# Earlier transposes, one more kept weight quarter, reordered start and split last stores in a fused fp32 conditional-layer kernel

## The chip, the cores and the metric

The kernel runs on one NeuronCore of one Trainium2 chip, so one span and one granted clock are recorded. The metric is the device time in microseconds (us) of one execution. Three runs of the kernel before took 1902.2, 1904.27 and 1903.6 us; their median is 1903.6 us.

## The reference, cut to what matters

The input `x` has 32 samples of 128 rows by 2048 columns in fp32. Layer 0 is a small conditional network with a residual: each sample picks one of eight session matrices, masks its channels, and adds the result to `x`. Layer 1 is a dense product with a 2048 by 2048 matrix, a low-rank part whose two experts are picked per row, and a second residual.

```python
xm = x * cmask[:, :, None]                       # layer 0
h = gelu(einsum('bct,bch->bht', xm, W_sess[ids]) + b_sess[ids][:, :, None])
x = x + (einsum('bht,hs->bst', h, W2) + b2[None, :, None]) * tmask[:, None, :]
base = einsum('btd,od->bto', x, W)               # layer 1
logits = einsum('btd,ed->bte', x, Wr) + one_hot(ids) * 5.0
gates = softmax over the two largest logits, scattered back to 8 experts
x = x + base + 2.0 * einsum('bter,bte,eor->bto', einsum('btd,erd->bter', x, A), gates, B)
```

## The kernel before, in words

**Split arithmetic.** Every fp32 operand of a matmul is split into a head (the value rounded to the TensorE format fp32r) and a rest. A product is three matmuls: head by head, head by rest, rest by head (lines 1265 to 1267). ScalarE (ACT) makes heads, VectorE (DVE) makes rests.

**Groups and tiles.** The samples go in 8 groups of four. Layer 1 of a group is a list of tiles; each is one 128 by 512 piece of the weights against two pairs of samples, six matmuls of 128x512. Group 0 has 136 tiles in the plain block order (`FIRST_STAGES`, line 58), groups 1 to 7 have 120 each (`STAGES`, line 64) by Winograd's scheme with seven block products, whose weight sums T1 to T4 are built and stored to DRAM during group 0 (`make_sums`, line 934; 17 builds, each a 1 MB load and a 1 MB store). Weight quarters of the plain matrix are B11, B12, B21, B22; the identity of the residual is added to B11 and B22. In group 0, B21 is used by stage 2 (tiles 32 to 47) and by stage 7 (tiles 84 to 99); in the later groups by stage 0 (tiles 0 to 15).

**Weight tiles come in two ways.** A split tile is loaded raw (256 KB, line 619) into one of 6 `raw` slots and split by ACT (line 812) and DVE (`rest`, line 920, called from line 1033) into one of 7 `right` slots, five tiles before its use (`AHEAD`). A kept tile was split once, stored to `right_kept` (512 KB, line 622), and is later loaded whole (512 KB, line 630). `KEPT` (line 116) lists the tiles of groups 1 to 7 that are kept: of stage 0 the even ones, 60 in all. `is_split_tile` (line 120) says which tiles are split: 120 in group 0, 104 in group 1, 60 in each later group. `all_stored` (line 336) lists which splits are stored.

**Layer 0 as quads.** One sample by 512 columns is a quad; 16 quads are a group. Its chain is: head and rest of `x` (lines 776, 922), the hidden product (PE), gelu (783), head and rest of the activation (791, 1012), the output product into `spare_ps`, the copy `delta` with its bias (798), the mask (1021), and the residual add (line 928, where `x1_ready` is told). Then the quad is transposed into `x1t`. For the first 28 quads the transpose is four TensorE matmuls (line 1310, which wait for `x1_ready`) and a copy by ACT (804) or, for the first three, by DVE (1059); later ones are transposed by DVE (1051).

**What sets the order.** Each engine runs a list written out by hand, one body step per tile (line 397 for SP, 859 ACT, 1142 DVE, 1397 PE). A quad that starts at step s has its output product after tile s+6, its mask and residual in DVE's step s+8, and its turn on PE after the tile given by `pe_turning_step` (line 156): s+10, pushed on while the output product of another quad is within one tile of it. That gives s+10 for six of quads 4 to 27 and s+11 to s+13 for the rest. ACT's copy follows one step later. SP issues every DMA of the program in one queue and in program order, six tiles ahead of PE (`SP_AHEAD`), so a wait on SP holds back all that follows. The load of a whole new row of `x` (1 MB, line 589) follows nine steps after the turn of the last quad of the row whose place it takes (line 477).

**The start** (lines 888 to 908 for ACT, 1218 to 1247 for DVE, 1410 to 1425 for PE): four quads of layer 0 run before the first tile. Tile 0 needs the left slice made from the transposes of quads 0 and 1 (`left_heads`, `left_rests`).

**The end**: the last two blocks of output, `c22` and `c21`, are stored by `store` (line 646), each as two DMAs of 512 KB after its last eviction (line 1068).

Of the kernel before, what the change touches and what calls it, by code (L numbers as in the profile page):

```python
# [22 lines left out]
PAIR = GROUP // 2  # L23
GROUPS = BATCH // GROUP
CHUNK = 512
CHUNKS = DIM // CHUNK
QUADS = GROUP * CHUNKS
# [3 lines left out]
DMA = 16  # L31
# [22 lines left out]
B11, B12, B22, B21 = 0, 1, 2, 3  # L54
# [50 lines left out]
def is_identity_tile(entry):  # L105
    _, _, source, quarter, k, j, *_ = entry
    return source == "B" and quarter in (B11, B22) and k // (CHUNK // P) == j
# [5 lines left out]

KEPT = [n for n, entry in enumerate(TILES) if (is_identity_tile(entry) if entry[8] in (1, 4) else n % 2 == 0)]
KEPT_AT = {key_of(TILES[n]): i for i, n in enumerate(sorted(KEPT))}


def is_split_tile(g, n):  # L120

    if g == 0:
        return n < N_FIRST // 2 or not is_identity_tile(FIRST_TILES[n])
    return not is_identity_tile(TILES[n]) if g == 1 else n not in KEPT


def slices_of(tiles):
# [27 lines left out]

def pe_turning_step(q):

    if q < START_QUADS:
        return q - 1
    n = EARLY_STEPS[q] + 10  # L160
    while any(n - 1 <= step + 6 <= n + 1 for step in EARLY_STEPS.values()):
        n += 1
    return n
# [12 lines left out]
def build(nc, x, ids, channels, lengths, sess, w2, b2, side_t, w4, bt, out):  # L176
    ctx = ExitStack()
    with ctx:
# [133 lines left out]
        def is_last(g):  # L312
            return known(g, GROUPS - 1)
# [16 lines left out]
        def is_split(g, n):  # L330
# [3 lines left out]
        all_splits = [at for at in all_tiles if is_split(*at)]  # L334
        split_numbers = {at: i for i, at in enumerate(all_splits)}
        all_stored = [(g, n) for g, n in all_splits
                      if (g == 0 and n < N_FIRST // 2 and is_identity_tile(FIRST_TILES[n])) or (g == 1 and n in KEPT)]
        stored_at = {key_of(tiles(g)[n]): (g, n) for g, n in all_stored}

        def split_no(g, n):  # L340
# [68 lines left out]
        def wait_evicted(engine, g, i, t, j):  # L409

            who = ends(g)[i][1]
            mine = sum(e[1] == who for e in ends(g)[:i])
            engine.wait_ge(act_evicted if who == "act" else ve_evicted,
                           4 * (ends_before(g, (who,)) + mine) + 2 * j + t + 1)
# [169 lines left out]
        def _(sp):  # L584
# [61 lines left out]
            def store(g, i):  # L646

                _, who, name, _ = ends(g)[i]
                place, half = area[name], name in ("c21", "c22")
                first = HALF if name in ("c12", "c22") else 0  # L650
                if first:
                    samples = [out[bass.ds(GROUP * g + PAIR * half + t, 1), :, first:first + HALF]
                               .rearrange("a s d -> (a s) d") for t in range(PAIR)]
                else:
                    pairs = out.rearrange("(n a) s d -> n a s d", a=PAIR)
                    samples = [pairs[bass.ds(GROUP // PAIR * g + half, 1), t, :, 0:HALF]
                               .rearrange("a s d -> (a s) d") for t in range(PAIR)]
                wait_evicted(sp, g, i, 1, 1)
                for t in range(PAIR):
                    sp.dma_start(samples[t], acc[:, place, t]).then_inc(stored[name], DMA)  # L660
# [93 lines left out]
                for group, i in stores_at(GROUPS - 1, n):  # L754
                    store(group, i)
            for name in area:
                sp.wait_ge(stored[name], PAIR * DMA * GROUPS)

        @block.gpsimd
        def _(pool):  # L760
# [6 lines left out]
        def _(sc):  # L767
# [46 lines left out]
            def left_heads(g, m):  # L814
                name, pair, _ = slices(g)[m]
                if m >= X_SLOTS:
                    sc.wait_ge(w_used, tile_no(g, last_tile_of_slice(g, m - X_SLOTS)) + 1)
                elif not known(g, 0):
                    before = 0 if known(g, 1) else 2
                    last_use = last_tile_of_slice(before, len(slices(before)) + m - X_SLOTS)  # L820
                    sc.wait_ge(w_used, tile_no(g - 1, last_use) + 1)
                if known(g, 0):
                    early = {"A11": 2, "A12": 6, "A21": 14, "A22": 16}[name]
                    sc.wait_ge(x1t_ready, early + 2 * (name in ("A11", "A12") and pair >= KPAIRS // 2))
                elif name in ("A11", "A12"):
                    sc.wait_ge(x1t_ready, quad_no(g, QUADS // 2))
                elif name in ("A21", "A22"):
                    sc.wait_ge(x1t_ready, quad_no(g, QUADS))
                else:
                    summed = {"S1": s1_ready, "S2": s2_ready, "S3": s3_ready, "S4": s4_ready}[name]  # L830
                    sc.wait_ge(summed, KPAIRS * (g - 1) + pair + 1)
                nc.scalar.copy(left[:, m % X_SLOTS, 0], quarter_of(name, pair)).then_inc(left_hi_ready, 1)  # L832
# [59 lines left out]
            for q in range(START_QUADS):  # L892
                for h in range(HALVES):
                    gelu(0, q, h, layer0_ps[h])
                act_heads(0, q, 0)
                if q == 1:
                    sc.wait_ge(w2_loaded, 2 * DMA)
                if q > 0:
                    delta_out(0, q - 1, spare_ps)
                if q + 2 <= START_QUADS:  # L900
                    x_heads(0, q + 2)
                if 0 < q <= 2:
                    right_heads(0, q - 1)
            left_heads(0, 0)
            sc.wait_ge(side_loaded, DMA)
            side_heads(0)
            delta_out(0, START_QUADS - 1, spare_ps)
# [10 lines left out]
        def _(ve):  # L918
# [81 lines left out]
            def act_head(g, q, h):  # L1000
                number = quad_no(g, q)
                ve.wait_ge(act_ready, HALVES * number + h + 1)
                if not (known(g, 0) and q < 1):
                    ve.wait_ge(delta_summed, number)
                nc.vector.tensor_copy(act_hi[:, h, :], act[:, h, :]).then_inc(act_hi_ready[h], 1)

            def act_rests(g, q, h):
                number = quad_no(g, q)
                if not (known(g, 0) and q < 1):
                    ve.wait_ge(delta_summed, number)  # L1010
                ve.wait_ge(act_hi_ready[h], number + 1)
                rest(act_lo[:, h, :], act[:, h, :], act_hi[:, h, :]).then_inc(act_lo_ready, 1)
# [11 lines left out]
            def add_identity(g, n):  # L1024
                k = tiles(g)[n][4]
                at = k % (CHUNK // P) * P
                piece = raw[:, raw_slot(g, n), at:at + P]
                ve.wait_ge(raw_loaded[raw_slot(g, n)], DMA * raw_loads(g, n))
                nc.vector.tensor_tensor(piece, piece, ident[:], ALU.add).then_inc(diag_ready, 1)
# [5 lines left out]
            def left_rests(g, m):  # L1035
                name, pair, _ = slices(g)[m]
                ve.wait_ge(left_hi_ready, slice_no(g, m) + 1)
                rest(left[:, m % X_SLOTS, 1], quarter_of(name, pair), left[:, m % X_SLOTS, 0]).then_inc(left_ready, 1)
# [16 lines left out]
            def copy_turned(q):  # L1055

                ve.wait_ge(quad_turned, q + 1)
                c, t = place_of(0, q)
                nc.vector.tensor_copy(x1t[:, c, t * CHUNK:(t + 1) * CHUNK], main_ps[q][:]).then_inc(x1t_ready, 1)  # L1059
# [61 lines left out]
            def side_rests(chunk):  # L1121
                at = slice(KH // 2 * chunk, KH // 2 * (chunk + 1))
                ve.wait_ge(side_hi_ready, chunk + 1)
                rest(side[:, at, 1], side_raw.rearrange("p (k n) -> p k n", n=SIDE)[:, at], side[:, at, 0]
                     ).then_inc(side_ready, 1)
# [92 lines left out]
            for q in range(START_QUADS):  # L1218
                if 0 < q <= 2:
                    add_identity(0, q - 1)  # L1220
                act_head(0, q, 1)
                for h in range(HALVES):
                    act_rests(0, q, h)
                if q + 2 <= START_QUADS:
                    x_rests(0, q + 2)
                if q == 0:
                    ve.wait_ge(consts_loaded, 2 * DMA)
                    for t in range(CHUNKS):
                        nc.vector.tensor_scalar(length_left[:, :, t], lengths_all[:], float(t * CHUNK), None,
                                                ALU.subtract).then_inc(table_step, 1)  # L1230
                    ve.wait_ge(table_step, 3 + CHUNKS)
                else:
                    mask(0, q - 1)
                    residual(0, q - 1)
                if 0 < q <= 2:
                    right_rests(0, q - 1)
                if q >= 2:
                    copy_turned(q - 2)
            left_rests(0, 0)
            mask(0, START_QUADS - 1)  # L1240
            residual(0, START_QUADS - 1)
            side_rests(0)
            copy_turned(2)
            for n in range(2):
                for to in splits_at(0, n):
# [222 lines left out]
```

## Time and profile before

| what | value |
|---|---|
| median of three runs | 1903.6 us (1902.2 to 1904.27) |
| the profiled execution | 1908.08 us |
| its span, first to last instruction | 1906.3 us |
| mean granted TensorE clock | 0.995 |
| DMA, read and written | 499.57 MB, mean 262 GB/s |

The profiled execution is one more run, 4.5 us above the median. Rows below are from it; times are us from the start of its span. An engine's idle time stands in square brackets with the instruction that ended it. "PE" is TensorE's matmuls, "SPq" the sequencer that issues the DMAs.

### The profile page before, as it was taken

The numbers are of one execution on the slowest core, as the hardware profiler recorded it, in microseconds if no ns is written. First come the engines' busy times: TensorE is split into PE (matmuls) and PEld (weight loads), VectorE is DVE, ScalarE is ACT, GpSimd is POOL, SyncE is SP. The second block draws the span as 40 slices with busy tenths as digits, with TensorE's granted clock in tenths as the row PEclk, the third lists the DMA queues.
The fourth block names the chain that finished last, engine by engine and source line by source line (L and its number), as shares of the span: only waits on it lengthen the run. The fifth ranks groups of instructions, "written<-read, shape, count | busy, mean of one in ns | idle before, by whom it ended". The sixth has DMA issues, their size and how long they took to land. (4 is left out here: it accounts for less than half of the span.)

```text
span 1906.3 us, 26328 instructions
## 1 busy us (share of the span) xinstructions
PE 1859.7 (98%) x8592; PEld 1531.3 (80%) x8592; DVE 1571.2 (82%) x3065; ACT 997.4 (52%) x1741; POOL 0.9 (0%) x6
## 2 busy tenths in 40 slices
PE   6999999999999999999999999999999999999998
PEld 4787787887878888788888888888888888888887
DVE  6899777899899888889789897898888888887534
ACT  5666465656654555445554455545554455543332
POOL 0000000000000000000000000000000000000000
PEclk8999999999999999999999999999999999999999
DMA  6898978878788678676677776786767867868886
GB/s 209 280 321 304 351 276 289 299 235 300 245 308 324 211 240 284 234 266 222 229 277 257 260 227 225 267 295 221 241 233 241 296 211 239 284 213 273 271 284 239
DMA packets 174216, 499.57 MB, mean 262 GB/s; under 512 B 19842, under 2 KB 24066, under 8 KB 165890
## 3 DMA queue, kind: packets, MB, share of 16 engines
q1 hardware_dynamic: 174082, 497.91, 76.8%
q8 instruction: 69, 1.13, 0.2%
q14 instruction: 65, 0.53, 0.1%
HBM read 415.52 MB, written 82.31 MB: 261 GB/s over the span
## 5 line engine op out<-in xcount | busy, mean ns | idle before, releaser
L1265 PE MATMUL main_ps<-right,left 128*128 128x512 f32 x1824 | 731.8, 401 | 15.6 <-DMA right<-right_kept 7.1
L1267 PE MATMUL main_ps<-right,left 128*128 128x512 f32 x1824 | 715.4, 392 | 0.0
L1266 PE MATMUL main_ps<-right,left 128*128 128x512 f32 x1824 | 713.5, 391 | 0.0
L812 ACT CAST right<-raw 128x512 fp32r<-128x512 f32 x584 | 358.3, 620 | 402.8 <-PE main_ps L1267 343.3
L920 DVE TENSOR_TENSOR right<-raw,right 128x512 fp32r<-128x512 f32 x584 | 397.0, 686 | 141.0 <-ACT right L812 139.6
L1265 PEld LDWEIGHTS main_ps<-right,left 128*128 128x128 f32 x1824 | 343.6, 188 | 82.9 <-DMA right<-right_kept 8.8
L1267 PEld LDWEIGHTS main_ps<-right,left 128*128 128x128 f32 x1824 | 343.2, 188 | 76.2
L1266 PEld LDWEIGHTS main_ps<-right,left 128*128 128x128 f32 x1824 | 344.6, 189 | 64.1
L1051 DVE STREAM_TRANSPOSE x1t<-rows 32x256 f32<-32x256 f32 x800 | 348.6, 436 | 12.9
L920 DVE TENSOR_TENSOR act_lo<-act,act_hi 128x512 fp32r<-128x512 f32 x256 | 175.5, 687 | 70.8 <-ACT act_hi L791 66.6
L783 ACT ACTIVATE act<-layer_ps,sess_raw 128x512 f32<-128x512 f32 x256 | 175.8, 687 | 51.0 <-PE layer_ps L1267 49.7
L798 ACT ACTIVATE delta<-layer_ps,b_col 128x512 f32<-128x512 f32 x98 | 67.4, 688 | 257.6 <-PE layer_ps L1267 257.5
L1021 DVE SCALAR_TENSOR_TENSOR masked<-iota,length_left,delta 128x512 f32<-128x512 f32 x128 | 95.8, 749 | 75.5 <-ACT delta L798 75.1
L791 ACT CAST act_hi<-act 128x512 fp32r<-128x512 f32 x226 | 140.4, 621 | 31.1 <-PE spare_ps L1267 11.0
L1265 PE MATMUL layer_ps<-x_hi,sess_hi 128*128 128x512 f32 x256 | 102.6, 401 | 12.3 <-DVE x_lo L920 10.2
L1068 DVE TENSOR_TENSOR acc<-acc,main_ps 128x512 f32<-128x512 f32 x156 | 99.5, 679 | 3.6 <-PE main_ps L1267 3.4
L1266 PE MATMUL layer_ps<-x_lo,sess_hi 128*128 128x512 f32 x256 | 102.1, 399 | 0.0
L1267 PE MATMUL layer_ps<-x_hi,sess_lo 128*128 128x512 f32 x256 | 101.8, 398 | 0.0
L920 DVE TENSOR_TENSOR left<-x1t,left 128x512 fp32r<-128x512 f32 x144 | 98.4, 683 | 0.7 <-ACT left L832 0.7
L832 ACT CAST left<-x1t 128x512 fp32r<-128x512 f32 x144 | 88.9, 618 | 4.3 <-DVE x1t L1059 4.3
L928 DVE TENSOR_TENSOR rows<-rows,masked 128x512 f32<-128x512 f32 x124 | 85.1, 686 | 1.4
L776 ACT CAST x_hi<-rows 128x512 fp32r<-128x512 f32 x124 | 76.8, 619 | 16.3 <-DMA rows<-x 16.3
(101 smaller groups left out, 1913.0 us busy)
## 6 DMA issues: line engine op xcount, KB each, us to landing
right<-right_kept SPq DMA_DIRECT2D x392, 512.0 KB, 4.7
raw<-w SPq DMA_DIRECT2D x288, 256.0 KB, 5.0
raw<-right_sums SPq DMA_DIRECT2D x256, 256.0 KB, 4.4
out<-acc SPq DMA_DIRECT2D x64, 512.0 KB, 7.3
right_kept<-right SPq DMA_DIRECT2D x60, 512.0 KB, 4.2
rows<-x SPq DMA_DIRECT2D x29, 1024.0 KB, 7.4
sums<-w SPq DMA_DIRECT2D x16, 1024.0 KB, 6.7
right_sums<-sums SPq DMA_DIRECT2D x16, 1024.0 KB, 6.9
```

The lines of the kernel that those rows point to most:

```text
L783: nc.scalar.activation(act[:, h, :], bank[:], ACT.Gelu, bias=sess_raw[:, place_of(g, q)[0] % 2, HID + h:HID + h + 1]).then_inc(act_ready, 1)
L791: nc.scalar.copy(act_hi[:, h, :], act[:, h, :]).then_inc(act_hi_ready[h], 1)
L812: nc.scalar.copy(right[:, slot_of(g, n), 0], raw[:, raw_slot(g, n)]).then_inc(w_hi_ready, 1)
L832: nc.scalar.copy(left[:, m % X_SLOTS, 0], quarter_of(name, pair)).then_inc(left_hi_ready, 1)
L920: return nc.vector.tensor_tensor(out_, whole, head.bitcast(F32), ALU.subtract)
L928: nc.vector.tensor_tensor(piece_of(g, q), piece_of(g, q), masked[:], ALU.add).then_inc(x1_ready, 1)
L1021: nc.vector.scalar_tensor_tensor(out=masked[:], in0=iota[:], scalar=left_, in1=delta[:], op0=ALU.is_lt, op1=ALU.mult).then_inc(masked_read ...
L1051: turned = nc.vector.transpose(to[:, :, i * BLOCK:(i + 1) * BLOCK], source[:, :, j:j + BLOCK])
L1068: nc.vector.tensor_tensor(to, to, bank(t, j)[:], ALU.add).then_inc(ve_evicted, 1)
L1265: nc.tensor.matmul(out_, left_hi, right_hi, start=start, stop=False, skip_group_check=resumed)
L1266: nc.tensor.matmul(out_, left_hi, right_lo, start=False, stop=False, skip_group_check=resumed)
L1267: return nc.tensor.matmul(out_, left_lo, right_hi, start=False, stop=stop, skip_group_check=resumed)
```

## The change

It has five parts. (1) `pe_turning_step` takes s+9 in place of s+10, and not below 122 for quads 26 and 27: 18 of the 24 quads that it places move, 12 of them by four tiles and 6 by one; quads 4, 9, 11, 13, 14 and 26 stay. With the turn move ACT's copy and SP's row load. (2) All 16 tiles of stage 0 are kept, not 8; group 0's tiles 84 to 99 are stored when they are split there, and group 1 loads them. Splits per group are then 120, 88 and 52 from group 2 on. (3) In the start, DVE copies the transposes of quads 0 and 1 ahead of the last quad's activation, and the left slice's head on ACT and rest on DVE come before the copy and mask of quad 2. (4) `side_rests(0)` moves ahead of the mask of quad 3. (5) The last group's `c22` and `c21` are stored in two halves of columns each, four DMAs of 256 KB, the first two as soon as the first half is evicted.

```diff
-KEPT = [n for n, entry in enumerate(TILES) if (is_identity_tile(entry) if entry[8] in (1, 4) else n % 2 == 0)]
+KEPT = [n for n, entry in enumerate(TILES) if entry[8] == 0 or
+        (is_identity_tile(entry) if entry[8] in (1, 4) else n % 2 == 0)]
...
-    return not is_identity_tile(TILES[n]) if g == 1 else n not in KEPT
+    return not is_identity_tile(TILES[n]) and TILES[n][8] != 0 if g == 1 else n not in KEPT
...
-    n = EARLY_STEPS[q] + 10
+    n = max(EARLY_STEPS[q] + 9, 122 if q >= 2 * QUADS - 6 else 0)
...
-                      if (g == 0 and n < N_FIRST // 2 and is_identity_tile(FIRST_TILES[n])) or (g == 1 and n in KEPT)]
+                      if (g == 0 and n < N_FIRST // 2 and is_identity_tile(FIRST_TILES[n])) or (g == 1 and n in KEPT)
+                      or (g == 0 and n >= N_FIRST // 2 and FIRST_TILES[n][2:4] == ("B", B21))]
...
+                if is_last(g) and half:
+                    for j in range(2):
+                        at = slice(j * CHUNK, (j + 1) * CHUNK)
+                        wait_evicted(sp, g, i, 1, j)
+                        for t in range(PAIR):
+                            sp.dma_start(samples[t][:, at], acc[:, place, t, at]).then_inc(stored[name], DMA)
+                    return
...
-                sp.wait_ge(stored[name], PAIR * DMA * GROUPS)
+                sp.wait_ge(stored[name], PAIR * DMA * (GROUPS + (name in ("c21", "c22"))))
...
+                if q == START_QUADS - 1:
+                    left_heads(0, 0)
                 if q > 0:
                     delta_out(0, q - 1, spare_ps)
...
-            left_heads(0, 0)
             sc.wait_ge(side_loaded, DMA)
...
+                if q == START_QUADS - 1:
+                    copy_turned(0)
+                    copy_turned(1)
                 act_head(0, q, 1)
                 for h in range(HALVES):
                     act_rests(0, q, h)
+                if q == START_QUADS - 1:
+                    left_rests(0, 0)
...
-                if q >= 2:
-                    copy_turned(q - 2)
-            left_rests(0, 0)
+            side_rests(0)
             mask(0, START_QUADS - 1)
             residual(0, START_QUADS - 1)
-            side_rests(0)
             copy_turned(2)
```

## Rows read from the trace of the kernel before

**Rows 1.** The page: busy time of each engine over the span.
```profile
PE 1859.7 (98%) x8592; PEld 1531.3 (80%) x8592; DVE 1571.2 (82%) x3065; ACT 997.4 (52%) x1741; POOL 0.9 (0%) x6
```
**Rows 2.** Windows: stretch, PE, PEld, DVE, ACT, POOL busy, PEclk, DMA share, GB/s.
```profile
60.00:200.00 140.00, 133.54 (x629) 107.87 (x628) 131.73 (x248) 90.44 (x163) 0.00 (x0) 1.00 0.87 303
200.00:350.00 150.00, 142.11 (x669) 116.43 (x667) 110.32 (x204) 82.61 (x151) 0.00 (x0) 0.99 0.83 293
350.00:587.00 237.00, 229.91 (x1053) 188.80 (x1053) 221.84 (x434) 141.34 (x249) 0.00 (x0) 0.99 0.84 286
...
1040.00:1266.00 226.00, 225.86 (x1046) 186.72 (x1045) 193.87 (x383) 118.47 (x205) 0.00 (x0) 1.00 0.75 250
```
**Rows 3.** Timeline of the start: PE, DVE and ACT, 24 to 37 us.
```profile
24.91 0.65 PE L1310 MATMUL main_ps<-ident,rows 128*128 128x128 f32 x4 [0.86 <-DVE rows L928]
25.38 0.68 DVE L1059 COPY x1t<-main_ps 128x512 f32<-128x512 f32 x1
28.90 0.68 DVE L1059 COPY x1t<-main_ps 128x512 f32<-128x512 f32 x1
29.62 0.62 ACT L832 CAST left<-x1t 128x512 fp32r<-128x512 f32 x1 [4.33 <-DVE x1t L1059]
31.01 0.79 PE L1265 MATMUL main_ps<-right,left 128*128 128x512 f32 x1 [5.45 <-DVE left L920]
...
36.30 0.40 PE L1265 MATMUL main_ps<-right,left 128*128 128x512 f32 x1
```
**Rows 4.** Timeline of PE at 312 to 314 us, tile 117 of group 0.
```profile
312.35 0.50 PE L1265 MATMUL main_ps<-right,left 128*128 128x512 f32 x1 [3.00 <-DMA right<-right_kept]
...
313.44 0.63 PE L1265 MATMUL main_ps<-right,left 128*128 128x512 f32 x1
```
**Rows 5.** Timelines: last matmul of tile s+9, then the residual, of quads 5, 6, 15, 25.
```profile
68.09 0.39 PE L1267 MATMUL main_ps<-right,left 128*128 128x512 f32 x1
70.72 0.68 DVE L928 TENSOR_TENSOR rows<-rows,masked 128x512 f32<-128x512 f32 x1
79.34 0.40 PE L1267 MATMUL main_ps<-right,left 128*128 128x512 f32 x1
85.27 0.68 DVE L928 TENSOR_TENSOR rows<-rows,masked 128x512 f32<-128x512 f32 x1
...
176.95 0.39 PE L1267 MATMUL main_ps<-right,left 128*128 128x512 f32 x1
180.07 0.69 DVE L928 TENSOR_TENSOR rows<-rows,masked 128x512 f32<-128x512 f32 x1
...
302.08 0.39 PE L1267 MATMUL main_ps<-right,left 128*128 128x512 f32 x1
303.03 0.69 DVE L928 TENSOR_TENSOR rows<-rows,masked 128x512 f32<-128x512 f32 x1
```
**Rows 6.** Timeline of ACT: heads of `x` that waited for a row load.
```profile
208.52 0.62 ACT L776 CAST x_hi<-rows 128x512 fp32r<-128x512 f32 x1 [3.99 <-DMA rows<-x]
...
311.07 0.62 ACT L776 CAST x_hi<-rows 128x512 fp32r<-128x512 f32 x1 [8.53 <-DMA rows<-x]
```
**Rows 7.** Waits of PE from 200 to 350 us: total, times, longest.
```profile
PE main_ps L1265 <- DMA right<-right_kept: 6.1, 4, 3.0
```
**Rows 8.** DMA from 224 to 275 us, group 0's stage 7: packets, MB, share of 16 engines.
```profile
DMA packets 4970, 15.67 MB, mean 307 GB/s; under 512 B 546, under 2 KB 802, under 8 KB 3942
...
q1 hardware_dynamic: 4966, 15.62, 88.0%
```
**Rows 9.** Windows after stage 7, and over group 3's stage 0 loads; columns as in rows 2.
```profile
275.00:300.00 25.00, 23.41 (x106) 18.68 (x106) 22.66 (x54) 16.16 (x32) 0.00 (x0) 1.00 0.61 209
...
802.00:835.00 33.00, 31.68 (x149) 25.96 (x147) 29.66 (x56) 14.97 (x26) 0.00 (x0) 1.00 0.93 333
```
**Rows 10.** Timeline of DVE at 396 us, in group 1's stage 1.
```profile
396.39 0.75 DVE L1021 SCALAR_TENSOR_TENSOR masked<-iota,length_left,delta 128x512 f32<-128x512 f32 x1 [0.60 <-ACT delta L798]
```
**Rows 11.** Timeline of SP at the end: the four last stores.
```profile
1899.07 3.58 SPq L660 DMA_DIRECT2D out<-acc  x4
```

## The prediction

> **What bounds the kernel now.** First the page: PE is busy 1859.7 us, 98% of the span, DVE 82%, ACT 52%, and POOL has 0.9 us of work [rows 1]. So TensorE sets the time, and no edit here takes matmuls out. Only time in which PE stands or runs at its lower clock can be won. Then the windows, to see where PE stands [rows 2]: 140 - 133.54 = 6.5 us from 60 to 200, 150 - 142.11 = 7.9 from 200 to 350, 237 - 229.91 = 7.1 in group 1, and 0.14 in a whole later group. Groups 2 to 7 have next to nothing to give; the prize is group 0, its start, and the tail.
>
> Last the timelines, to see what ends these waits. At the start PE stands 5.45 us for the left slice, and its first matmuls then come some 0.42 us apart in place of 0.23, the lower of two clock levels (1.2 against 2.4 GHz), until 36.30, twelve of them [rows 3]: 12 x 0.19, about 2.3 us. The lower level also came after an idle time of 3.00 us, for a kept tile, at 312.35 [rows 4].
>
> **The change part by part.** Group 0 has 136 tiles from 31 to 350 us, so a step is about 2.35 us; a tile of a later group takes 226/120 = 1.88.
>
> *Start.* Now copy(0) runs at 25.38 and copy(1) only at 28.90, and PE begins 2.11 us after that [rows 3]. After, copy(1) follows copy(0) and ends near 26.7; ACT's head (0.62) ends near 27.4; DVE meanwhile does the activation's head and two rests (until about 28.3) and the left rest (0.68), so PE begins near 29.06: 1.95 us earlier. PE's idle is then 3.5 us, and after 3.00 us the lower level was seen as well [rows 4], so I count only 0.35 of the 2.3 as saved. The copy `delta` of quad 2 moves back behind the left head, some 2.8 us, with its mask and residual behind it; PE wants that quad only after tile 1, near 36 us, which covers it. If it does not, about 1.2 of the gain goes. `side_rests` comes earlier than needed, at no price: what follows it waits for PE's next turn. Take **-2.3** (from -3.5, with half of the clock's cost gone too, to -0.8).
>
> *Turns, 60 to 200.* A turn one step earlier comes after tile s+9. Its matmuls wait for the residual, which DVE does in step s+8 but is late with. Compare the end of tile s+9 with the end of the residual [rows 5]: for quad 5, 68.48 and 71.40, 2.9 late; quad 6, 79.74 and 85.95, 6.2; quad 15, 3.4; quad 25, 1.25. So it stands for 14 of the 18 moved quads. PE would wait there, in order, with all later tiles queued behind the four transposes. A wait moves PE back, and what is late is then less late: the delays don't add up but reach the largest of each cluster, 6.2 (quads 5 to 10) and 3.4 (quads 15 to 18), 9.6 together. On the other side such a wait swallows PE's own waits behind it, since loads, ACT and DVE catch up during it: at most the 6.5 us of idle here [rows 2], 9.6 - 6.5 = 3.1 net. ACT's copy one step earlier stands at the head of ACT's queue until PE has turned; the heads of the next splits, of `x` and gelu wait behind it, and DVE's rests behind those; the five tiles of lead (11.7 us) cover that. I take **+2**, nearer to the swallowed sum because DVE waits inside the same stretch too (131.73 busy of 140); ends -2 (a third of the idle goes, as `x1t` is ready earlier) and +9.6.
>
> *Turns, 200 to 350.* The same, with smaller lateness (1 to 2.4 us; quad 25's 1.25 is typical): **+2**, ends 0 and +8 (several one after the other).
>
> *Row loads.* SP's 1 MB load of a row follows nine steps after the last turn of a row. ACT waited 3.99 us at 208.52 and 8.53 at 311.07 for such loads [rows 6]: those that follow quads 15 and 23, which both move by four tiles, some 9 us. That covers both waits; the two other loads move by one tile. Each moved load goes ahead of four tiles' raw loads on the one queue (1 MB, about 2.9 us later at the price below), which the 14 us of SP's lead hide. What it brings PE: four waits for kept tiles, 6.1 us together, the longest 3.0 [rows 7], and that one ended right behind such a row load, and cost the lower clock behind it (0.63 us matmuls still at 313.44 [rows 4]), which I put at 1.3, inside the 0.75 to 2.25 that a mean clock of 0.99 over 150 us leaves [rows 2]. 3.0 + 1.3 goes; of the other 4.9 of idle I take 2.2. **-6.5**, ends -9.2 (7.9 + 1.3) and 0 (the kept tile is late for another reason).
>
> *B21 stores in stage 7.* Sixteen stores of 512 KB, 8.39 MB, come where DMA moves 15.67 MB at 88% of 51 us [rows 8], 2.86 us a MB: 24.0 us of DMA. Spare are 0.12 x 51 = 6.1 there and 0.39 x 25 = 9.8 right after [rows 9]. The lead of a split tile is 11.7 us. The nearest row for a queue this full is group 3's stage 0, share 0.93, where PE stood 1.3 of 33 us [rows 9]; 1.3 x 51/33 = 2.0. Take **+2**, ends 0 (all hidden) and +8.1 (24.0 - 15.9).
>
> *B21 in later groups.* Group 1 loads 16 kept tiles where it loaded 16 raw ones and stored 8 splits: the same bytes. Each later group loads 8 x 256 KB more, 2.1 MB or 6.0 us, against 0.07 x 33 = 2.3 spare; the 3.7 us left lie within a lead of six tiles, 11.3 us. Without that cover it is 3.7 in a group. **+0.3**, ends 0 and +4 (one group uncovered). DVE and ACT lose 16 splits in group 1 and eight in each later group: worth **0** while PE has next to no idle time in groups 2 to 7; in group 1 DVE already waits (0.60 at 396.39 [rows 10]), so it isn't what the stalls behind that hang on; end -7.1, all idle of the group.
>
> *Tail.* The last stores wait for the last evictions and are issued at 1899.07 and after [rows 11]. The last pair halves from 1.05 to 0.52 MB: at most 0.52 x 2.86 = 1.5 us. Two more issues on SP lie ahead of the last pair, so I take **-1.3**, ends -1.5 and 0. Against it stands a rule of the Trainium skill, "DMA: Bandwidth & Descriptors", section "Rules for kernel authors": many small transfers should be joined into one large one, with at least 1 MiB for full bandwidth. By it the term would be 0 and the sum 1.3 less of a gain.
>
> **Sum:** -2.3 + 2 + 2 - 6.5 + 2 + 0.3 + 0 - 1.3 = -3.8. The profiled execution, 1908.1 (span 1906.3 and 1.8 around it), would be 1904.3. It stands 4.5 us over the median of the runs; carried to the median, 1903.6 - 3.8 = **1899.8 us**. About 0.2%, 3.8 us, is what a measurement of this kernel can tell from no change, so the forecast lies on that line.
>
> **The rivals.**
> *The waits swallow each other* (faster). The late residuals cost PE nothing net, because each wait takes the place of one that PE had anyway, and the stores are hidden: -2.3 - 6.5 - 1.3 = -10.1, 1893.5. For it: DVE is busy only 110 of 150 us after 200 [rows 2], so it can catch up. Against: 6.2 us at quad 6 is as much as all idle of its stretch.
> *The queue fills in stage 7* (slower). It decides once a raw tile lands later than its lead of 11.7 us. With 24.0 us of stores against 6.1 spare, the backlog reaches 17.9 us if SP issues it all, and SP, with one queue, also holds the row load back: +8.1 for +2, and half of the row gain (3.3) lost, -3.8 + 6.1 + 3.3 = +5.6, 1909.2. For: 88% already. Against: the splits pace the stores, and the stretch behind is at 61%.
> *PE falls in step with DVE* (about level to slower). The 9.6 us are not swallowed: -3.8 + 7.6 = +3.8, 1907.4. For: DVE is at 94% from 60 to 200. Against: a quad's lateness shrinks with every delay before it.
> *The earlier steps bring nothing.* The rows come early but the kept tile is still late, and the turns wait where they did: -2.3 - 1.3 and +2 to +4 for the rest, 1903.5.
>
> **How the numbers follow.** Forecast case 0.40, its own range 1897 to 1903; swallowed 0.23; full queue 0.17; in step with DVE 0.11; nothing 0.09. The forecast sits on the 3.8 line, so half of it counts as faster: 0.20 + 0.23 = 0.43 faster. Same: 0.20 + 0.09 = 0.29. Slower: 0.17 + 0.11 = 0.28. The range reaches from 1892 (past the swallowed case, less than 1 in 10 below) to 1910 (past the full queue, about 1 in 10 above).
>
> **What would show it.** Start: tile 0 near 29.1, with the lower clock behind it. Turns: transposes that wait for `rows` from DVE, 2 to 6 us at quads 5 and 6, and fewer waits for other things behind them; idle from 60 to 200 of 7 to 10 us. Rows: ACT's waits at 208 and 311 gone, and the 3.0 us wait for a kept tile with them. Stores: stage 7 at a share near 1.0 and PE waits for `right` of no more than 2 us together. Later groups: spans unchanged within 0.5. Tail: last store landed some 1.3 us sooner after the last matmul. The forecast is wrong if PE's idle from 60 to 200 grows by more than 5, if raw loads end PE waits in stage 7, or if the wait for the kept tile stays.

## The result, and the profile after

The changed kernel took **1917.4 us** (median of 4 runs, 1915.6 to 1919.6) against 1902.9 of the kernel before (1900.9 to 1904.3): a ratio of 1.0073, interval 1.0059 to 1.0086, some 14 us slower. The forecast was 1899.8, and its range ended at 1910. The profiled execution of the changed kernel took 1915.62 us, with a span of 1913.8. It lies 1.8 us below the median of its kernel, and the profiled execution of the kernel before, 1908.08 us, lies 5.2 above that of its own, so the two traces are 7.5 us apart where the medians are 14.5: the traces show where the time went, and the experiments how much.

The page (busy time by engine; the queue's packets, MB, share):

```profile
PE 1858.8 (97%) x8592; PEld 1532.5 (80%) x8592; DVE 1536.6 (80%) x3001; ACT 961.8 (50%) x1677; POOL 0.9 (0%) x6
...
q1 hardware_dynamic: 175810, 518.88, 79.2%
```

PE does the same matmuls as in [rows 1], in 0.9 us less, and DVE and ACT do less. So what was lost is time in which PE stood. The windows say where (columns as in [rows 2]):

```profile
60.00:200.00 140.00, 123.79 (x576) 100.44 (x575) 120.19 (x225) 84.00 (x154) 0.00 (x0) 0.98 0.84 292
200.00:350.00 150.00, 139.82 (x660) 114.23 (x659) 110.58 (x206) 80.37 (x145) 0.00 (x0) 0.99 0.93 341
350.00:587.00 237.00, 230.38 (x1057) 189.66 (x1056) 213.18 (x418) 135.86 (x240) 0.00 (x0) 0.99 0.82 280
...
1040.00:1266.00 226.00, 225.99 (x1048) 187.05 (x1047) 189.52 (x376) 114.13 (x197) 0.00 (x0) 1.00 0.77 259
```

From 60 to 200 us PE stands 16.2 us, not 6.5, and from 200 to 350 10.2, not 7.9, with DMA at 93% there: 12.0 us more together. Group 1 and the later groups are as they were: the kept B21 tiles cost these nothing and gain them nothing. What ended PE's waits from 60 to 350 us (total, times, longest), first in the kernel before:

```profile
PE main_ps L1265 <- DMA right<-right_kept: 7.1, 5, 3.0
PE spare_ps L1310 <- DVE rows L928: 1.9, 2, 1.1
```

Then in the changed kernel:

```profile
PE spare_ps L1324 <- DVE rows L940: 20.2, 11, 3.6
PE spare_ps L1324 <- DVE acc L940: 2.7, 2, 1.9
PE main_ps L1279 <- ACT acc L853: 2.5, 2, 2.0
PE spare_ps L1324 <- issue: 1.0, 1, 1.0
```

Line 1324 is the transpose (1310 before), line 940 the residual (928). Thirteen transposes wait for a residual, 22.9 us in all, where before two did, 1.9 us. The waits for kept tiles are gone altogether. So the waits for residuals grew by 21.0 us and all of PE's idle time by 12.0: some 9 us of its other waits went.

The start, PE's timeline (compare [rows 3]):

```profile
22.71 0.66 PE L1324 MATMUL main_ps<-ident,rows 128*128 128x128 f32 x4 [0.86 <-DVE rows L940]
...
26.65 0.80 PE L1279 MATMUL main_ps<-right,left 128*128 128x512 f32 x1 [3.28 <-DVE left L932]
27.24 0.63 PE L1280 MATMUL main_ps<-right,left 128*128 128x512 f32 x1
```

Everything ran 2.2 us sooner here before the reordered part began (the turn of quad 1 at 22.71, not 24.91; a run below with the old start has it as early), so the time to read is from that turn to tile 0: 6.10 us before, 3.94 now, 2.16 gained. The matmuls behind it still stand at the lower clock (0.63 us long).

The end, SP's and PE's timelines (compare [rows 11]):

```profile
1909.95 0.83 SPq L667 DMA_DIRECT2D out<-acc  x2
...
1908.81 0.39 PE L1281 MATMUL main_ps<-right,gated_t 128*128 128x512 f32 x1
```

Before, the last pair of stores and the last matmul were:

```profile
1901.81 0.84 SPq L660 DMA_DIRECT2D out<-acc  x2
...
1900.66 0.39 PE L1267 MATMUL main_ps<-right,gated_t 128*128 128x512 f32 x1
```

From the last matmul's start to the end of the span it is 1913.8 - 1908.8 = 5.0 us; before it was 1906.3 - 1900.7 = 5.6. All traces below agree: 5.6 without the quarters, 5.0 to 5.1 with them. The quarters bring 0.6. The last pair is issued 1.1 to 1.2 us after the last matmul's start in both, so what became shorter is the time from its issue to the end.

### The profile page after: what moved, and what is told of

It is laid out like the page before. It is cut to its first block, busy times and chain, and to the rows that moved or that the text cites. A ratio compares the mean times of both kernels' runs of the same rounds, so it can differ in the third digit from the quotient of the medians.

```text
span 1913.8 us, 26172 instructions
## 1 busy us (share of the span) xinstructions
PE 1858.8 (97%) x8592; PEld 1532.5 (80%) x8592; DVE 1536.6 (80%) x3001; ACT 961.8 (50%) x1677; POOL 0.9 (0%) x6
## 4 chain that ended last, share of the span: by engine, by line
PE 68%; DMA 1%; DVE 0%; issue 0%; SPq 0%
PE main_ps L1279 18%; PE main_ps L1281 17%; PE main_ps L1280 17%; PE layer_ps L1279 4%; PE layer_ps L1281 4%; PE layer_ps L1280 4%; PE spare_ps L1356 2%; DMA right<-right_kept 1%; PE side_ps L1356 1%; PE side_ps L1361 1%; PE spare_ps L1361 1%; PE side_ps L1408 0%; DVE acc L1080 0%; DVE right L932 0%; DVE x_lo L932 0%
## 5 line engine op out<-in xcount | busy, mean ns | idle before, releaser
L823 ACT CAST right<-raw 128x512 fp32r<-128x512 f32 x520 | 319.1, 620 | 351.1 <-PE main_ps L1281 295.7
L932 DVE TENSOR_TENSOR right<-raw,right 128x512 fp32r<-128x512 f32 x520 | 355.0, 688 | 153.8 <-ACT right L823 152.3
L932 DVE TENSOR_TENSOR x_lo<-rows,x_hi 128x512 fp32r<-128x512 f32 x124 | 85.1, 686 | 0.3
```

What stands on the lines that cost most here:

```text
L823: nc.scalar.copy(right[:, slot_of(g, n), 0], raw[:, raw_slot(g, n)]).then_inc(w_hi_ready, 1)
L932: return nc.vector.tensor_tensor(out_, whole, head.bitcast(F32), ALU.subtract)
```

## The experiments

Times are ratios to the kernel before on the same chip; 0.001 is 1.9 us.

**First round: each part by itself.**

*The changed kernel with the turns put back.*
```diff
-    n = max(EARLY_STEPS[q] + 9, 122 if q >= 2 * QUADS - 6 else 0)
+    n = EARLY_STEPS[q] + 10
```


> The changed kernel with the turn rule of the kernel before (s+10); the four other parts stay. Theory A (the late residuals cost the time: PE's waits ahead of the transposes add up, and ACT stands behind its copy meanwhile): about 1900 us, 14 to 20 us under the changed kernel, 2 to 4 under the kernel before; the waits for kept tiles at 200 to 350 us come back in part, since the row loads move back with the turns. Rival B (the B21 stores fill the DMA queue and make everything in group 0 late): still 1912 or more, with waits of PE for split tiles in stage 7.

Measured: 1908.8 us, ratio 1.0024 (1.0014 to 1.0034). Neither theory's number: the turns are the larger cost, and something else in the change costs too.

*The turns alone*, the reverse edit on the kernel before.

> The kernel before with the new turn rule alone. Theory A: about 1919 us, +14 to +20 on the kernel before, with the waits ahead of the transposes as in the changed kernel (about 25 us in 13 to 15 waits) and the kept-tile waits gone. Rival B: at most +4, about 1905, as DVE and ACT catch up without the DMA load.

Measured: 1917.2 us, 1.0079 (1.0061 to 1.0097), +13 by the medians and +15 by the ratio, about as theory A has it. The waits of PE from 60 to 350 us:

```profile
PE spare_ps L1310 <- DVE rows L928: 21.0, 11, 3.6
PE spare_ps L1310 <- DVE acc L928: 2.7, 2, 1.9
PE spare_ps L1310 <- issue: 2.3, 2, 1.3
PE main_ps L1265 <- ACT acc L842: 1.0, 2, 0.5
```

The same waits as in the changed kernel, with none for kept tiles. This run has the old start, and its tile 0 came at 28.82, so 2.2 us of difference ahead of the reordered part are the run's own.

*B21 alone* (the three edits of `KEPT`, `is_split_tile` and `all_stored` on the kernel before).

> The kernel before with B21 kept and stored, alone. Theory A: within 3 us of the kernel before (1900 to 1906), with a DMA share of 0.9 or more from 200 to 350 us and some more waits for kept tiles. Rival B: +8 to +12, about 1912.

Measured: 1911.6 us, 1.0041 (1.0026 to 1.0057), about +8. This is rival B's number, so B21 costs by itself, and theory A was too narrow. But PE waits for no split tile. The waits from 225 to 290 us, of all engines but SP:

```profile
ACT right L814 <- DMA raw<-w: 21.4, 10, 4.1
DVE right L922 <- ACT right L814: 16.1, 7, 3.8
...
PE main_ps L1267 <- ACT acc L844: 3.6, 1, 3.6
...
PE spare_ps L1312 <- issue: 3.0, 1, 3.0
```

It is ACT that waits for raw tiles, in order, and what stands behind the head in its queue (`delta`, copies, evictions) comes late: PE stands 3.0 us at a turn and 3.6 us for an eviction. SP's waits and its timeline show one thing that holds the raw tiles back:

```profile
SPq L638 <- DMA right_sums<-sums: 26.1, 4, 7.1
```
```profile
253.43 1.76 SPq L621 DMA_DIRECT2D raw<-w  x1
262.27 0.33 SPq L638 DMA_DIRECT2D sums<-w  x1
...
263.12 0.43 SPq L621 DMA_DIRECT2D raw<-w  x1
```

The load of the next build waits until the build's own store has landed, and the stores of B21 (16 in this stretch) have filled the queue: a build's store lands 14.2 us after its issue, as the median, against 7.3 before. From 255 to 262 us SP issues nothing, with the raw loads behind it. The other is the queue itself: a raw tile takes 11.3 us from issue to landing here, as the median, against 6.0 before. The runs below part the two.

*The start alone.* Its edit is parts (3) and (4) of the change.

> The kernel before with the reordered start alone. Both theories: about 2.2 us off, 1900.7, with PE idle of some 3.5 us ahead of tile 0 and the lower clock still behind it. If the earlier start only lets the next waits grow (side, quad 2), 0 to -1.

Measured: 1901.8 us, 0.999 (0.998 to 1.0): about -1.9, as expected, at the edge of what can be told.

**Second round: the mechanisms.**

*Residual first*, on the turns alone.
```diff
                         mask(group, q)
+                        residual(group, q)
...
-                    for group, q in quads_at(g, n, 8):
-                        residual(group, q)
```


> The kernel before with the turn rule s+9, and DVE does the residual right behind the mask in step s+8, ahead of the rests of a split, of x and of the left slice (0.6 to 1.9 us less from mask to residual). Theory C (each wait is the length of the chain from PE's own output product over ACT's delta and DVE's queue to the residual, and so comes anew at each quad): the waits ahead of the transposes fall by 1 to 1.8 us each, from some 27 to about 10 us, and the time from 1917 to 1903 to 1908. Rival D (what repeats them is ACT standing behind its copy, which starves DVE): at most 5 us less, 1912 or more.

Measured: 1909.75 us, 1.0032 (1.0021 to 1.0044). By the ratios about 9 us of the 15 are back. The waits from 60 to 350 us:

```profile
PE spare_ps L1309 <- DVE rows L928: 13.1, 11, 3.2
PE spare_ps L1309 <- DVE acc L928: 1.7, 2, 1.4
```

It is still 13 waits, each shorter by 0.7 us on average (from 23.7 to 14.8). So DVE's order between mask and residual is part of each wait; the time came out slower than theory C's range, as less than 1 us a wait went.

*ACT's copy one step later*, on the turns alone.
```diff
-                    for group, q in pe_turns_at(g, n, 1):
+                    for group, q in pe_turns_at(g, n, 2):
```


> The kernel before with the turn rule s+9, and ACT's copy of the transposes one step later (two after the turn), so that ACT does a step's other work before it stands behind the turn. Theory C: the waits ahead of the transposes stay as long as they are, 1915 to 1919. Rival D: DVE's idle for ACT's heads right behind each turn (1.4 us in the kernel with s+9 alone) goes, the waits shrink by a third or more, 1908 or less.

Measured: 1918.6 us, 1.0082 (1.0063 to 1.0101), the waits 20.0 us in 11 and 2.7 in 2. Rival D falls: ACT's standing at the copy is a result of the waits and not what renews them.

*Build loads two steps later*, on B21 alone.
```diff
-                            if build_step_of(i) + 12 == v and i + 2 < BUILDS:
+                            if build_step_of(i) + 14 == v and i + 2 < BUILDS:
```


> The kernel before with B21 kept and stored, and SP issues the load of the next build two steps later (14 steps behind its predecessor's, not 12). Theory M (with the stores the build's own store lands 14 to 15 us after its issue, and SP stands in line for it, 7 to 9 us at a time, with the raw loads behind it): SP's waits for build stores fall from 26 us in 225 to 290 us to under 10, ACT's waits for raw tiles from 21 to under 10, and the time from 1911.6 to 1904 to 1907. Rival N (the bytes alone fill the queue): 1910 or more, as the raw tiles are as late as before.

Measured: 1902.7 us, 0.9996 (0.9985 to 1.0006): the time of the kernel before, and 1.3 us under theory M's range. SP's waits from 225 to 290 us:

```profile
SPq L621 <- DVE right L922: 21.2, 11, 4.0
SPq L624 <- DVE right L922: 13.8, 9, 4.4
SPq L638 <- DMA right_sums<-sums: 3.7, 2, 2.7
```

Theory M holds for SP's wait. It misses for the raw tiles: ACT still waits 17.1 us for them there, and PE 4.8 us for ACT's eviction at tile 102, in a stretch in which the queue stays full. So the 9 us may be the price of SP's waits without being the cost of B21; that takes the same move without B21, in the third round.

*Row loads two steps earlier*, with the start alone.
```diff
-                out_ += [(group, q) for group, q in pe_turns_at(g, n, 3 + SP_AHEAD) if q % CHUNKS == CHUNKS - 1
+                out_ += [(group, q) for group, q in pe_turns_at(g, n, 1 + SP_AHEAD) if q % CHUNKS == CHUNKS - 1
```


> The kernel before with the reordered start, and the load of a row of x two steps earlier (seven steps after the turn, not nine). If the row loads, and not the turns, brought the waits for kept tiles to an end: the waits of PE for kept tiles at 195 to 310 us (6 us in four) shrink to 3 or less and the time is 1897 to 1900, under the 1901.8 of the reordered start alone. If it was the turns' own delay that hid them: 1901 to 1903.

Measured: 1901.0 us, 0.9982 (0.9972 to 0.9991), the interval overlapping with that of the start alone. The waits from 190 to 350 us:

```profile
PE main_ps L1268 <- DMA right<-right_kept: 5.8, 4, 2.4
```

With the start alone they were 5.2 us in four. So moving the row loads by two steps does not take these waits away. Two steps are less than the four that the change moves two of these loads by; a move by four without the turns was not tried.

**Third round: a better version, and what the turns hide.**

*No turns, no B21*: the start, the quarters and the later build loads on the kernel before.

> The kernel before with the reordered start, the stores in quarters and the build loads two steps later; no turn moved, B21 as before. Theory M (PE's waits for kept tiles at 195 to 310 us come from SP standing in line for a build's store, with the kept loads behind it, in the kernel before too): the kept-tile waits (5 us in four) and the clock cost behind them go, 1894 to 1898. If the kept tiles are late for another reason: 1900 to 1901.5, as the start and the quarters alone give.

Measured: **1892.7 us**, 0.9947 (0.9934 to 0.996), 8 to 13 us faster than the kernel before and under both ends of what theory M expected. PE's waits from 60 to 350 us, then SP's:

```profile
PE main_ps L1275 <- DMA right<-right_kept: 1.1, 1, 1.1
```
```profile
SPq L636 <- DMA right_sums<-sums: 3.5, 3, 2.7
```

In the kernel before, the same of SP's rows is:

```profile
SPq L636 <- DMA right_sums<-sums: 35.0, 10, 7.7
```

So SP stood in line for the builds' stores 35 us in the kernel before already, and most of PE's waits for kept tiles (7.1 us in five from 60 to 350) went with it.

*The same with B21 kept.*

> The changed kernel with the turns at s+10 and the build loads two steps later. Theory M: B21 costs no more than the 5 us wait for ACT's eviction at tile 102 that stays with the later build loads, so 1897 to 1902, 7 or more under the changed kernel with s+10 alone (1908.8). If the stores' bytes cost it: 1905 or more.

Measured: 1899.2 us, 0.998 (0.9971 to 0.9989). It lies 6.5 us over the run without B21, and 9.6 under the changed kernel with the turns put back. PE stands 5.8 us for ACT's evictions and 3.2 for kept tiles:

```profile
PE main_ps L1279 <- ACT acc L853: 5.8, 2, 4.9
PE main_ps L1279 <- DMA right<-right_kept: 3.2, 3, 2.2
```

The time lies in theory M's range, and yet these four runs speak against it for the cost of B21:

| start reordered | B21 as before | B21 kept |
|---|---|---|
| build loads as before | 0.9990 (no quarters) | 1.0024 |
| build loads two steps later | 0.9947 | 0.9980 |

The later loads are worth 8 us, with B21 and without it (0.6 of the 8 without it are the quarters'). B21 costs 6 to 7 us, with either build loads. To within some 4 us, which the intervals leave, the two costs stand side by side: that B21 makes SP's waits longer is at most a part of what it costs. ACT's waits for raw tiles from 225 to 290 us go with B21 too, and hardly with SP's waits. In the version without B21 and with the later loads there are none; with the start alone, with the turns put back and in this run they are:

```profile
ACT right L812 <- DMA raw<-w: 0.2, 1, 0.2
ACT right L823 <- DMA raw<-w: 21.8, 10, 4.0
ACT right L823 <- DMA raw<-w: 16.5, 7, 3.7
```

What B21 adds to the traffic there, its 16 stores, is the cause that is left. No run stored B21 elsewhere, so that step is argued.

*The changed kernel with later build loads.*

> The changed kernel, turns at s+9, with the build loads two steps later. If the turns' waits swallow what the stores cost (the two parts alone give +13 and +7.5 and together only +14): 1914 to 1917, as good as no change, with the waits ahead of the transposes of some 23 us as they are. If the two costs stand side by side: 1908 to 1911.

Measured: 1916.4 us, 1.0067 (1.0053 to 1.008), against 1.0073 for the change as it is: no change. With the turns at s+9 PE waits for residuals just as long (19.6 us in 11, 2.7 in two) and is late enough that SP's waits cost it nothing more. Against the run before this one, the turns cost 17 us.

*Residual first, turns at s+10*, on the run without turns and B21.

> As the run with the reordered start, the quarters and the later build loads, and DVE does the residual right behind the mask, turns at s+10. Theory C: what is left of the waits ahead of the transposes at s+10 (1 to 2 us in all) goes, 0.5 to 2 us less than without; if other waits take their place, the same time or up to 2 us more.

Measured: 1897.4 us, 0.997 (0.996 to 0.9979), slower than without by some 4 to 5 us; the waits for residuals are gone, and 2.7 us for kept tiles in two have come, though SP stands only 2.1 us for builds' stores. Its one profiled execution took 1894.4 us and shows no more than that, so where the median's other microseconds lie stays open.

## Why the prediction was wrong, by its own steps

**Turns (+2 and +2): the step that failed.** The lateness of the residuals was read rightly from [rows 5], and PE waits there much as forecast: 2.98 us at quad 5 (2.9 forecast), 3.65 at quad 15 (3.4), 1.40 at quad 25 (1.25). What failed is the sentence that a wait moves PE back and makes what is late less late, so that the delays don't add up but reach the largest of each cluster. It held at quad 6 alone, which waits 2.52 us right after quad 5's 2.98 and had been read as 6.2 late. Over all they add up: thirteen waits, 22.9 us, of which 14.7 lie ahead of 200 us, where the forecast had 9.6. The reason is that the way to a quad's residual begins at PE's own output product of that quad, so a delay of PE moves both of its ends. Quad 20 in the changed kernel (PE, ACT and DVE):

```profile
242.26 0.39 PE L1281 MATMUL spare_ps<-act_hi,w_lo 128*128 128x512 f32 x1
...
248.61 0.63 PE L1324 MATMUL spare_ps<-ident,rows 128*128 128x128 f32 x4 [1.22 <-DVE rows L940]
...
242.69 0.69 ACT L809 ACTIVATE delta<-spare_ps,b_col 128x512 f32<-128x512 f32 x1 [4.06 <-PE spare_ps L1281]
...
244.77 0.69 DVE L932 TENSOR_TENSOR act_lo<-act,act_hi 128x512 fp32r<-128x512 f32 x1 [3.10 <-ACT act_hi L802]
...
246.51 0.75 DVE L1033 SCALAR_TENSOR_TENSOR masked<-iota,length_left,delta 128x512 f32<-128x512 f32 x1
...
247.78 0.69 DVE L940 TENSOR_TENSOR rows<-rows,masked 128x512 f32<-128x512 f32 x1
```

PE's output product ends at 242.65. ACT has stood 4.06 us for it, and does `delta`, a gelu and a head of the next activation; DVE stands 3.10 us for that head and then does its rests, the mask, a split's rest and the residual, which ends at 248.47, 5.8 us after the product. PE's own work between the product and the turn takes 4.7 us, so it stands 1.22. In the kernel before, the stretch from product to residual is 5.8 us at quad 20 as well. At seven of the thirteen quads it is the same before and after to 0.1 us (quad 25: 5.34 and 5.33); at five it is shorter and still too long, and at one longer. So PE's earlier waits bring such a turn little, and it waits anew.

At quad 15 it is DVE's own queue (PE, ACT and DVE):

```profile
182.44 1.09 PE L1324 MATMUL spare_ps<-ident,rows 128*128 128x128 f32 x4 [3.65 <-DVE rows L940]
...
183.56 0.59 ACT L815 COPY x1t<-spare_ps 128x512 f32<-128x512 f32 x1 [4.81 <-PE spare_ps L1324]
...
180.34 0.75 DVE L1033 SCALAR_TENSOR_TENSOR masked<-iota,length_left,delta 128x512 f32<-128x512 f32 x1
181.00 0.69 DVE L932 TENSOR_TENSOR right<-raw,right 128x512 fp32r<-128x512 f32 x1
181.61 0.69 DVE L940 TENSOR_TENSOR rows<-rows,masked 128x512 f32<-128x512 f32 x1
...
184.69 1.29 DVE L932 TENSOR_TENSOR right<-raw,right 128x512 fp32r<-128x512 f32 x2 [1.47 <-ACT right L823]
```

DVE is busy there without a break from 168 us to the residual, with `delta` ready at 174.73 and the mask only at 180.34. Behind it ACT stands 4.81 us at its copy and DVE, out of ACT's heads, 1.47 us, though moving the copy alone changed nothing. From 60 to 200 us DVE's busy time falls from 131.7 to 120.2 us: it lost time along with PE.

The other half of the step held in part: such waits do swallow PE's other waits, some 9 us from 60 to 350 us, but only 4 of them ahead of 200 us, where 6.5 were forecast. With the row loads that move along, the turns were put at +2 + 2 - 6.5 = -2.5, and alone they measured +13 to +15. Shown: where PE waits, that it waits anew at each such quad, and that DVE's order around the residual is a part of it (some 9 us off). Open: how each wait divides between ACT's part of the way, DVE's part and DVE's other work.

**Row loads (-6.5): the right waits gone for another reason.** The kept-tile waits of [rows 7] do vanish, and with them some 7 us. But the turns alone do it with PE late, and earlier row loads alone don't. In [rows 4] and the queue a row load lay just ahead of the kept tile that was late. Most of these waits go when SP no longer stands for the builds' stores (7.1 us to 1.1). Not all is explained by it: ahead of that row load SP had stood only 1.5 us for a store, the tile was 3.0 late, and the last run still has 2.7 us in two. I took the neighbour in the queue for the cause, without asking what SP had stood for.

**B21 stores (+2, ends 0 and +8.1): mis-sized.** Alone they cost about 8, the end and not the value taken. The value was scaled from group 3's stage 0, where PE stood 1.3 us at a share of 0.93; with the stores the queue ran at 100%. The second rival named the place, the first half of the way (raw tiles later, SP holding back what follows) and nearly the price of the bytes, +8.1, at 0.17. The runs show 6 to 7 us, with SP's long waits or without them.

**What the prediction did not see.** SP's waits for the builds' stores, 35.0 us in the kernel before, are in none of its terms. The Trainium skill, "DMA: Bandwidth & Descriptors", section "Rules for kernel authors", advises to issue a DMA early and to wait on its semaphore late. These runs agree on the wait: moved two steps later, with the load behind it, it is worth 9 us with B21 (1911.6 to 1902.7), and most of the 9 us between the start alone and the version without turns and B21.

**What held.** B21 in the later groups: 225.99 of 226 us busy in group 4's stretch, nothing either way. Relief of DVE and ACT: nothing in group 1 (idle 6.6 against 7.1). Start: 2.16 us in the trace against 1.95 + 0.35; the lower clock stayed. The tail's sign held and its size didn't: 0.6 against 1.3. The two more issues are not the reason, as the last pair is issued as soon after the last matmul as before; from that issue to the end of the span it is 3.9 us where it was 4.5, so the 0.52 MB less took off 0.6 and not the 1.5 of the forecast's price. By the rule of the Trainium skill that the prediction names ("DMA: Bandwidth & Descriptors", section "Rules for kernel authors": join many small transfers into one large one), read as a term of 0, it would have been nothing; the 0.6 lies between.

**The sum.** By parts alone: turns +13 to +15, B21 +8, start -1.9, tail -0.6, so +18 to +20; together +14. The missing 4 to 6 us, with an interval about as wide, fit what the turns' waits hide of the other waits: later build loads are worth 9.6 us with the turns put back (1908.8 to 1899.2) and 1.0 with them (1917.4 to 1916.4). The third rival (PE in step with DVE) named the side of the larger cost, at 0.11 and +3.8; but it let each cluster count once, took it as not swallowed and kept the row gain, and none of the three came so.

## What to carry to other kernels

An operation moved up in an in-order queue to where its input is late puts that lateness into every round, if the engine that makes the input feeds on this one; count each round's wait in full unless the maker is shown to run on meanwhile. When a load is late, look also at what its issuing queue stood for ahead of the issue, and not only at the bytes beside it. An edit that brings the time back need not have removed the cost: try it without the change too, as it may pay just as much there. Where two parts both make the same engine wait, measure each alone: one can hide the other, so that undoing either looks too cheap.

## What the runs showed that was not expected

With the stores of B21 the queue ran at 100.1% of 16 engines from 225 to 280 us, 392 GB/s, and with later build loads at 101.1% and 407 GB/s; the median raw tile (256 KB) then took 10.7 to 11.3 us from issue to landing, against 6.0 before and 4.6 in the fastest version. Keeping B21, and with it the full queue, cost 6 to 7 us, and SP's waits for builds' stores some 8 beside it, full queue or not. The same kernel's time also spreads more than thought: 1900.4 to 1908.4 us in 23 runs of the kernel before, so a single run can't show a difference of a few us.
